# A block of patch embedding, linear attention and quantised feed-forward: a scale read where it was made, single planes at the end, and products of zeros

## The chip, the cores and the metric

The kernel runs on one core of one Trainium2 chip. The metric is the device time of one execution in microseconds (us), as the median of several executions. A profiled execution gives the trace that is read here.

## The reference, cut to what matters

The input is 128 images, each cut into 16 patches of 768 numbers, so 2048 tokens. They pass through a two-layer embedding, an attention block with a decaying state and a quantised feed-forward part, with a layer norm behind each block.

```python
h = _L0_tok_ref(x, W1, b1, W2, b2)             # silu between two linear layers, 768 -> 256 -> 256
h = _layernorm(h + _L0_attn_ref(h, ...))       # five learned mixes of h and its shift; state over 16 tokens
h = _layernorm(h + _L0_ffn_ref(h, w1, conv_w, conv_b, w2))

def act_quant(x):                              # a scale for each token: largest size in its row
    scale = 127.0 / clip(max(abs(x), axis=-1), 1e-05)
    return clip(round(x * scale), -128, 127) / scale

# feed-forward: 256 -> 1024, convolution over three tokens, silu, 1024 -> 256
h = bit_linear(x, w1); h = depthwise_conv1d(h, conv_w, conv_b); h = silu(h); h = bit_linear(h, w2)
```

The second `bit_linear` needs the largest size of each token over all 1024 hidden numbers before the first of them can be rounded.

## The kernel before, in words

The tokens are taken in four pieces (0 to 3) of 512, each in four tiles of 128. All four pieces pass through the same steps. There is one table, `ORDER`, of steps such as `conv3.2`, step `conv3` of piece 2, and every engine runs its own steps in the order of that table. A step waits by semaphores for the steps whose results it reads, so what stands behind a waiting step on the same engine waits too. `BANKS` gives each result of TensorE one of the eight banks of its result memory. A step that begins to write a bank waits until the last reader of that bank is done.

The steps that matter here, in the order in which a piece passes through them. The number behind a name is a half of the tokens, a half of the features, or a plane.

- `m..`, `em..`, `pm..`: the five mixes w, k, r, v, g. TensorE's product, VectorE's addition and product (L901), GpSimd's addition (L1131). `w1`, `w2`, `k`, `r`, `v`, `g` are the projections of them.
- `kda` to `kdd`, `a0` to `a3`, `at`, `sa`, `sb`, `o`: the products over pairs of tokens and the weighted sums; `eo`, `ov`, `pw`, `n`: the norm of each head (L985 is `n`).
- `t`: transposes back to features (L524); `et`: their bias and scale on ScalarE; `yg`: times the gate on VectorE (L993); `yh`, `y`: residual and output projection in one bank (L546).
- `l`, `lr`, `nb`, `ln`: layer norm (statistics on VectorE, the power on GpSimd at L1148, the rest on ScalarE); `am`: largest size; `xq`: rounded values (L770); `qt`, `eqt`: their transposes.
- `u`: the first feed-forward product (L575), `eu` its evacuation, `tu`: transposes (L584), giving eight planes of 128 features by 512 tokens; `c`: the middle tap on ScalarE (L797); `conv`: the two outer taps on VectorE (L1048, L1051).
- `silu` (L806), `ab` (the sizes, L815) by pairs of planes on ScalarE; `big1` to `big3`: the running largest of two pairs on VectorE (L1061); `bf`: the larger of the two planes left (L1066); `mx`: transposed on TensorE (L591), `emx`: the largest of each token (L1071).
- `sc2`: scale and its inverse, three short operations; `s2`: TensorE spreads the scale over all partitions into a bank (L564); `es2`: ScalarE copies that bank into `S2` (a part of `xw`); `ys`: VectorE multiplies two planes by it (L1085); `yr`: ScalarE rounds them (L824); `fs`, `fa`: the second product (L600, L606).
- `ef`, `bs`, `rr`, `nd`, `fin`: inverse scale with residual (L1092), statistics, GpSimd's power (L1148), shift, and the last norm on ScalarE (L762); then the store.

`xq` of a piece writes the tile `xw`. Its last users are then `big3` and, through `S2`, `ys3` of the piece before, and `to_whole` waits for `ys3`:

```python
            def to_whole(half, it):
                act.wait_ge(*made(f"am{half}", it))
                if it:
                    act.wait_ge(*made("ys3", it - 1))
```

## Time and profile before

| | |
|---|---|
| Median of 3 executions | 300.48 us (299.03 to 301.94) |
| Profiled execution, its time | 298.06 us |
| Profiled execution, its span in the trace | 296.2 us |
| TensorE busy | 255.5 us, 86% of the span |
| VectorE busy | 230.8 us, 78% |
| ScalarE busy | 183.1 us, 62% |
| GpSimd busy | 78.9 us, 27% |
| Mean granted clock of TensorE | 0.953 of full |

The span is what the trace covers. The profiled execution's own time lies 1.86 us above it. Shares of busy time are means over stages that differ: a stage in which TensorE is always busy stands beside one in which it waits for ten microseconds.

### The profile page before, as it was taken

To read this page: it belongs to the slowest core of one execution; us is meant where nothing else is said; L and a number is where in the kernel's file an instruction comes from. 1 tells how busy PE (TensorE), PEld (TensorE's weight loads), DVE (VectorE), ACT (ScalarE), POOL (GpSimd) and SP (SyncE) were. 2 spreads that over 40 slices of the span, in tenths; PEclk is the share of its full clock that TensorE was granted. 3 is DMA by queue.
4 is the path that set the end of the run, shared out by engine and by line. 5 is a ranking of instruction groups with operands and counts; after the bars stand their busy time and mean duration, and the time that the engine had idled before them with its cause. 6 is when DMAs were issued, how large, how long until landed. Compare 5 with 4: busy or idle time off the path is not lost.

```text
span 296.2 us, 4098 instructions
## 1 busy us (share of the span) xinstructions
PE 255.5 (86%) x1311; PEld 146.9 (50%) x1311; DVE 230.8 (78%) x444; ACT 183.1 (62%) x287; POOL 78.9 (27%) x72
## 2 busy tenths in 40 slices
...
PEclk9999999999999999999999999999999977996577
...
DMA packets 5188, 13.67 MB, mean 46 GB/s; under 512 B 752, under 2 KB 2096, under 8 KB 4784
## 3 DMA queue, kind: packets, MB, share of 16 engines
...
## 4 chain that ended last, share of the span: by engine, by line
PE 74%; DVE 8%; issue 7%; ACT 6%; DMA 2%; ACTq 0%; POOLq 0%; POOL 0%; DVEq 0%
PE bank L374 20%; PE bank L387 14%; PE bank L474 5%; PE bank L546 5%; PE bank L575 4%; PE bank L606 4%; PE bank L584 4%; PE bank L514 4%; PE bank L492 3%; DMA tokw_sb<-in_tokw 2%; PE bank L428 1%; PE bank L412 1%; DVE tops L1061 1%; PE bank L451 1%; DVE y L1048 1%
## 5 line engine op out<-in xcount | busy, mean ns | idle before, releaser
L1131 POOL TENSOR_TENSOR mix<-mix,h 128x512 f32<-128x512 f32 x40 | 51.3, 1305 | 91.5 <-DVE mix L901 91.4
L387 PE MATMUL bank<-xT,tokw_sb 128*128 128x512 f32 x96 | 44.3, 601 | 0.1
L1148 POOL TENSOR_TENSOR rs<-mv,cst 128x2 f32<-128x2 f32 x16 | 13.4, 840 | 85.1 <-DVE mv L1002 84.9
L901 DVE SCALAR_TENSOR_TENSOR mix<-bank,col,delta 128x512 f32<-128x512 f32 x40 | 28.1, 743 | 4.3 <-PE bank L374 4.1
L374 PE MATMUL bank<-mix,attw_sb 128*128 128x512 f32 x64 | 29.8, 601 | 0.0
L387 PEld LDWEIGHTS bank<-xT,tokw_sb 128*128 128x128 f32 x96 | 17.6, 192 | 22.0 <-issue 18.9
L797 ACT ACTIVATE y<-bank,col 128x512 f32<-128x512 f32 x32 | 23.8, 776 | 0.3 <-PE bank L584 0.3
L1048 DVE SCALAR_TENSOR_TENSOR y<-bank,col,y 128x480 f32<-128x480 f32 x32 | 22.7, 710 | 1.6 <-ACT y L797 1.6
L1051 DVE SCALAR_TENSOR_TENSOR y<-bank,col,y 128x480 f32<-128x480 f32 x32 | 23.0, 718 | 1.1
L606 PE MATMUL bank<-w2q,y 128*128 128x256 f16 x128 | 18.8, 305 | 5.3 <-ACT y L824 5.3
L1141 POOL TENSOR_TENSOR ostd<-ovar,cst 128x8 f32<-128x8 f32 x8 | 13.1, 1643 | 36.5 <-DVE ovar L979 36.3
L648 ACT ACTIVATE ut<-bank,inv 128x512 f32<-128x512 f32 x32 | 20.6, 691 | 3.2 <-PE bank L575 3.2
L584 PE MATMUL bank<-cst,ut 128*128 128x128 f32 x128 | 18.2, 276 | 4.2 <-ACT ut L648 4.0
L881 DVE TENSOR_TENSOR delta<-h 128x480 f32<-128x480 f32 x8 | 5.2, 653 | 20.5 <-ACT h L648 20.5
L546 PE MATMUL bank<-attw_sb,og 128*128 128x256 f32 x64 | 16.7, 414 | 4.4 <-DVE og L993 4.4
L1085 DVE TENSOR_TENSOR y<-y,xw 128x1024 f32<-128x1024 f32 x16 | 18.7, 1219 | 2.0 <-ACT xw L648 2.0
L606 PEld LDWEIGHTS bank<-w2q,y 128*128 128x128 f16 x128 | 13.2, 110 | 13.9 <-ACT y L824 8.4
L584 PEld LDWEIGHTS bank<-cst,ut 128*128 128x128 f32 x128 | 14.5, 143 | 10.8 <-ACT ut L648 7.4
L824 ACT ACTIVATE y<-y 128x1024 f32<-128x1024 f32 x16 | 16.6, 1058 | 4.4 <-DVE y L1085 4.0
L374 PE MATMUL bank<-xpa,attw_sb 32*128 32x512 f32 x64 | 18.2, 629 | 0.0
L374 PEld LDWEIGHTS bank<-mix,attw_sb 128*128 128x128 f32 x64 | 11.5, 190 | 13.2 <-issue 12.6
L575 PE MATMUL bank<-w1q,xqT 128*128 128x512 bf16 x64 | 17.0, 380 | 1.1 <-ACT xqT L648 1.0
(127 smaller groups left out, 491.0 us busy)
## 6 DMA issues: line engine op xcount, KB each, us to landing
...
```

Source lines behind the costliest of these rows:

```text
L374: last = nc.tensor.matmul(ps(name, it)[0:rows, 0:TILES[it] * P], lhs[t], rhs[t], start=(t == 0), stop=(t == n - 1))
L387: last = nc.tensor.matmul(ps(f"z{j}", it)[:, 0:c], tokw_sb[:, t, j * P:(j + 1) * P], xT[:, t, 0:c], start=(t == 0), stop=(t == KT - 1))
L546: last = nc.tensor.matmul(ps(f"y{half}", it)[:, q * D:(q + 1) * D], og[:, j, cut], w("wo", j), start=False, stop=(q == 1 and j == 1))
L575: last = nc.tensor.matmul(ps(f"u{job}", it)[:, :], xqT[:, j, n * P:(n + 1) * P], w1q[:, j, part * CH:(part + 1) * CH], start=(j == 0), sto ...
L584: last = nc.tensor.transpose(ps(f"tu{m}", it)[:, n * P:(n + 1) * P], ut[:, n, m * P:(m + 1) * P], ident)
L606: last = nc.tensor.matmul(ps(f"f{n // 2}", it)[:, (n % 2) * D:(n % 2 + 1) * D], yq[:, m, n * P:(n + 1) * P], w2q[:, m, :], start=False, st ...
L648: nc.scalar.activation(dst, s, func, bias=bias, scale=scale).then_inc(made(name, it)[0], 1)
L797: nc.scalar.activation(y[:, m, 0:c], ps(f"tu{m}", it)[:, 0:c], ACT.Identity, bias=col[:, C_CB + m:C_CB + m + 1], scale=col[:, C_CW + 3 * m ...
L901: nc.vector.scalar_tensor_tensor(out=mix[:, 2 * PLANE[name] + j, 0:t], in0=ps(f"m{name}{j}", it)[:, 0:t], scalar=col[:, c:c + 1], in1=delt ...
L1048: nc.vector.scalar_tensor_tensor(out=c3[:, :, 1:L], in0=u3[:, :, 0:L - 1], scalar=col[:, c:c + 1], in1=c3[:, :, 1:L], op0=ALU.mult, op1=AL ...
L1051: nc.vector.scalar_tensor_tensor(out=c3[:, :, 0:L - 1], in0=u3[:, :, 1:L], scalar=col[:, c + 2:c + 3], in1=c3[:, :, 0:L - 1], op0=ALU.mult ...
L1131: nc.gpsimd.tensor_tensor(mix[:, n, 0:c], mix[:, n, 0:c], h0s[it % 2][:, j, 0:c], ALU.add).then_inc(made(f"pm{name}{j}", it)[0], 1)
```

## The change

Four things are done.

- **The scale stays in its bank.** `es2` and `S2` go. `ys` reads the bank that `s2` wrote. `sc2` signals after the reciprocal, ahead of the inverse scale, which has a semaphore of its own that `ef` waits for. `xq` of a piece waits for `big3` of the piece before and no longer for `ys3`.
- **The last piece ends otherwise.** Its planes 6 and 7 get silu singly (`sj6`, `sj7`), are transposed by TensorE (`tq6`, `tq7`), and VectorE takes each token's largest size straight from the bank (`rm6`, `rm7`). There is no `ab3`, no `big3`. `amx` takes the largest of three numbers. Scaling and rounding of these planes are single too (`yx`, `yz`). The last norm is one VectorE operation for each tile (`fl`, subtract and multiply) in place of `nd` and ScalarE's `fin`.
- **Products of zeros** (`hot0` to `hot5`: 5, 5, 5, 3, 4 and 6 products of 128 x 512) stand between TensorE's steps at the end of the last piece, in a bank that nobody reads.
- **The whole table** `ORDER`, and `BANKS` with it, is written anew for all pieces.

```diff
+HOT = (5, 5, 5, 3, 4, 6)
...
-za0.0 za1.0 z1.0 z0.0 ez1.0 ez0.0 za0.1 h0.0 h1.0 eh0.0 d0.0 x0.0 za1.1 eh1.0 d1.0 x1.0 xa.0 cen.0 xb.0 exa.0 mwk0.0 exb.0 mwk1.0 emw0.0 z0.1 emw1.0
+za0.0 za1.0 z0.0 z1.0 ez0.0 ez1.0 za0.1 h1.0 h0.0 eh1.0 d1.0 x1.0 za1.1 eh0.0 d0.0 x0.0 xa.0 cen.0 xb.0 exa.0 mwk0.0 exb.0 idb.0 mwk1.0 emk0.0 emw0.0
...
+hot0.3 ab1.3 c6.3 big1.3 hot1.3 silu2.3 conv6.3 c7.3 ab2.3 conv7.3 hot2.3 sj6.3 big2.3 tq6.3 sj7.3 tq7.3 bf.3 hot3.3 rm7.3 mx.3 rm6.3 fs.3 emx.3
+hot4.3 amx.3 sc2.3 nd1.2 nd0.2 sl.3 fin0.2 hot5.3 ys0.3 ys1.3 yr0.3 ys2.3 yr1.3 fa0.3 fa1.3 yx6.3 yr2.3 fa2.3 yx7.3 fa3.3 yz6.3 fa4.3 yz7.3 fa5.3
+fin1.2 fa6.3 fa7.3 ef1.3 bs1.3 ef0.3 rr1.3 fl1.3 bs0.3 rr0.3 fl0.3
...
-            def spread_scale(job, scale, scaled, it):
-                pe.wait_ge(*last_made(scaled, it))
+            def spread_scale(job, it):
+                pe.wait_ge(*made("sc2", it))
...
+            def plane_to_tokens(m, it):
+                pe.wait_ge(*made(f"sj{m}", it))
+                begin(f"tq{m}", it)
+                for n in range(TILES[it]):
+                    last = nc.tensor.transpose(ps(f"tq{m}", it)[:, n * P:(n + 1) * P], y[:, m, n * P:(n + 1) * P], ident)
+                over(last, f"tq{m}", it)
+
+            def keep_busy(n, it):
+
+                if n < 4:
+                    pe.wait_ge(*made(f"conv{n + 4}", it))
+                if n == 0:
+                    begin("hot", it)
+                for _ in range(HOT[n]):
+                    last = nc.tensor.matmul(ps("hot", it)[:, :], zerob[:, :], zerob[:, :].unsqueeze(1).to_broadcast([P, NT, P]), start=True, stop=True)
+                over(last, f"hot{n}", it)
...
             def to_whole(half, it):
                 act.wait_ge(*made(f"am{half}", it))
                 if it:
-                    act.wait_ge(*made("ys3", it - 1))
+                    act.wait_ge(*made("big3", it - 1))
...
-            def es2(it):
-                if it:
-                    act.wait_ge(*last_made("ys", it - 1))
-                evac("s2", "es2", it, S2[:, 0:TILES[it] * P], ACT.Copy)
...
+            def one_silu(m, it):
+                plane = y[:, m, 0:TILES[it] * P]
+                act.wait_ge(*made(f"conv{m}", it))
+                nc.scalar.activation(plane, plane, ACT.Silu).then_inc(made(f"sj{m}", it)[0], 1)
...
+            def plane_largest(m, it):
+                n = TILES[it]
+                dve.wait_ge(*made(f"tq{m}", it))
+                nc.vector.tensor_reduce(am3[:, 0:n, m - 6], ps(f"tq{m}", it)[:, 0:n * P].rearrange("p (n c) -> p n c", n=n), AX.X, ALU.max,
+                                        apply_absolute_value=True).then_inc(made(f"rm{m}", it)[0], 1)
+
+            def amx(it):
+                n = TILES[it]
+                dve.wait_ge(*made("emx", it))
+                for m in (6, 7):
+                    dve.wait_ge(*made(f"rm{m}", it))
+                nc.vector.tensor_reduce(am2[:, 0:n], am3[:, 0:n, :], AX.X, ALU.max).then_inc(made("amx", it)[0], 1)
...
+                nc.vector.reciprocal(sc2[:, cut], am2[:, cut]).then_inc(signal, 1)
+                nc.vector.tensor_scalar(inv2[:, cut], am2[:, cut], wmean[:, 1:2], None, ALU.mult).then_inc(inv2_made, 1)
...
-                nc.vector.tensor_tensor(planes, planes, S2[:, 0:c].unsqueeze(1).to_broadcast([P, 2, c]), ALU.mult).then_inc(made(f"ys{two}", it)[0], 1)
+                nc.vector.tensor_tensor(planes, planes, ps(job, it)[:, 0:c].unsqueeze(1).to_broadcast([P, 2, c]), ALU.mult).then_inc(made(f"ys{two}", it)[0], 1)
...
+            def last_norm(half, it):
+                dve.wait_ge(*made(f"rr{half}", it))
+                for n in (2 * half, 2 * half + 1):
+                    r = h1s[it % 2][:, n, :]
+                    last = nc.vector.tensor_scalar(r, r, mv2[:, n, 0:1], rs2[:, n:n + 1], ALU.subtract, ALU.mult)
+                last.then_inc(made(f"fl{half}", it)[0], 1)
```

What the change does to the order is shown at three places, where the rows are the built instructions in the order of their engine. First TensorE (PE) at the end of piece 3, from the last transposes `tu` on: before, and then after the change. The rows with `tops` are `mx`, those with `sc` are `s2` or `sl`, `colsum` is `fs`, and `w2q` is `fa`.

```order
L584 MATMUL bank<-cst,ut 128x128 x16
L591 MATMUL bank<-cst,tops 128x128 x4
L564 MATMUL bank<-cst,sc 128x128 x4
L600 MATMUL bank<-colsum,lessw 128x512 x2
L606 MATMUL bank<-w2q,y 128x256 x32
```

```order
L586 MATMUL bank<-cst,ut 128x128 x16
L610 MATMUL bank<-zerob 128x512 x15
L600 MATMUL bank<-cst,y 128x128 x8
L610 MATMUL bank<-zerob 128x512 x3
L593 MATMUL bank<-cst,tops 128x128 x4
L619 MATMUL bank<-colsum,lessw 128x512 x2
L610 MATMUL bank<-zerob 128x512 x4
L566 MATMUL bank<-cst,sc 128x128 x4
L610 MATMUL bank<-zerob 128x512 x6
L625 MATMUL bank<-w2q,y 128x256 x32
```

The transposes of the two planes and 28 products of zeros now stand between the last `tu` and the first `fa`, and `fs` has moved ahead of the spreading of the scale.

Second ScalarE (ACT) where piece 3's layer norm (`h_1`, from a bank) meets piece 2's scaling: before, and then after. The rows with `y<-y` are `yr.2`, `xw<-h_1` is `xq.3`, `xqT` is `eqt.3`, `ut` is `eu.3`, and `xw<-bank` is `es2.2`.

```order
L754 ACTIVATE h_1<-bank,nb,rs 128x256 x2
L648 ACTIVATE xw<-bank 128x512
L754 ACTIVATE h_1<-bank,nb,rs 128x256 x2
L824 ACTIVATE y<-y 128x1024 x3
L770 ACTIVATE xw<-h_1,sc 128x256 x2
L824 ACTIVATE y<-y 128x1024
L770 ACTIVATE xw<-h_1,sc 128x256 x2
L648 ACTIVATE xqT<-bank 128x2x256 x2
L648 ACTIVATE ut<-bank,inv 128x512 x5
```

```order
L773 ACTIVATE h_1<-bank,nb,rs 128x256 x4
L789 ACTIVATE xw<-h_1,sc 128x256 x2
L843 ACTIVATE y<-y 128x1024
L667 ACTIVATE xqT<-bank 128x2x256
L843 ACTIVATE y<-y 128x1024 x3
L789 ACTIVATE xw<-h_1,sc 128x256 x2
L667 ACTIVATE ut<-bank,inv 128x512
L667 ACTIVATE xqT<-bank 128x2x256
L667 ACTIVATE ut<-bank,inv 128x512 x4
```

The first `xq.3` has moved ahead of all four `yr.2`, and the row of `es2.2` is gone.

Third GpSimd (POOL) from piece 2's mixes (`h_0`) to the end of piece 3's (`h_1`): before, and then after. The rows with `rs` are `lr` of piece 2 first and then `rr` of piece 1.

```order
L1131 TENSOR_TENSOR mix<-mix,h_0 128x512 x3
L1141 TENSOR_TENSOR ostd<-ovar,cst 128x8 x2
L1148 TENSOR_TENSOR rs<-mv,cst 128x2 x2
L1131 TENSOR_TENSOR mix<-mix,h_1 128x512 x8
L1148 TENSOR_TENSOR rs<-mv,cst 128x2
L1131 TENSOR_TENSOR mix<-mix,h_1 128x512 x2
```

```order
L1186 TENSOR_TENSOR mix<-mix,h_0 128x512 x10
L1196 TENSOR_TENSOR ostd<-ovar,cst 128x8 x2
L1186 TENSOR_TENSOR mix<-mix,h_1 128x512 x4
L1203 TENSOR_TENSOR rs<-mv,cst 128x2
L1186 TENSOR_TENSOR mix<-mix,h_1 128x512 x4
L1203 TENSOR_TENSOR rs<-mv,cst 128x2
L1186 TENSOR_TENSOR mix<-mix,h_1 128x512
```

The two `lr.2` stood ahead of all mixes of piece 3, and now stand behind four of them and eight of them.

## Rows read from the trace of the kernel before

**Rows 1.** The page: TensorE's busy time, granted clock in 40 slices, GpSimd's largest group.

```profile
PE 255.5 (86%) x1311; PEld 146.9 (50%) x1311; DVE 230.8 (78%) x444; ACT 183.1 (62%) x287; POOL 78.9 (27%) x72
...
PEclk9999999999999999999999999999999977996577
...
L1131 POOL TENSOR_TENSOR mix<-mix,h 128x512 f32<-128x512 f32 x40 | 51.3, 1305 | 91.5 <-DVE mix L901 91.4
```

**Rows 2.** Windows: stretch and length, busy time of PE, PEld, DVE, ACT, POOL; clock; DMA.

```profile
120.00:180.00 60.00, 59.62 (x331) 35.49 (x330) 56.27 (x111) 45.62 (x72) 19.44 (x16) 1.00 0.02 5
180.00:220.00 40.00, 36.22 (x220) 20.16 (x218) 37.94 (x82) 27.87 (x46) 14.58 (x12) 1.00 0.04 15
```

**Rows 3.** Timeline of TensorE: start, length, count; in brackets idle time and releaser.

```profile
0.99 4.02 PE L362 MATMUL bank<-zerob 128*128 128x512 bf16 x9 [0.99 <-POOL zerob L1123]
...
207.67 2.76 PE L575 MATMUL bank<-w1q,xqT 128*128 128x512 bf16 x12 [1.01 <-ACT xqT L648]
```

**Rows 4.** Timeline, all engines, from piece 3's attention to its first plane.

```profile
229.11 0.68 DVE L985 TENSOR_TENSOR og<-bank,ostd 128x512 f32<-128x512 f32 x1
...
231.82 1.10 PE L524 MATMUL bank<-cst,og 128*128 128x128 f32 x8
...
234.58 0.77 ACT L648 ACTIVATE og<-bank,col 128x512 f32<-128x512 f32 x1
...
235.86 0.69 DVE L993 TENSOR_TENSOR og<-og,sg 128x512 f32<-128x512 f32 x1
...
236.60 5.41 PE L546 MATMUL bank<-attw_sb,og 128*128 128x256 f32 x16 [3.68 <-DVE og L993]
...
245.94 4.63 DVE L1085 TENSOR_TENSOR y<-y,xw 128x1024 f32<-128x1024 f32 x4 [0.20 <-ACT xw L648]
...
250.66 0.91 ACT L770 ACTIVATE xw<-h,sc 128x256 f32<-128x256 f32 x2
...
257.92 1.45 ACT L797 ACTIVATE y<-bank,col 128x512 f32<-128x512 f32 x2 [0.34 <-PE bank L584]
```

**Rows 5.** Timeline: the second half of piece 3's last convolution on VectorE.

```profile
270.43 0.72 DVE L1051 SCALAR_TENSOR_TENSOR y<-bank,col,y 128x480 f32<-128x480 f32 x1
```

**Rows 6.** Windows of one microsecond, columns as in Rows 2.

```profile
238.00:239.00 1.00, 1.00 (x4) 0.76 (x3) 0.96 (x2) 0.00 (x0) 0.00 (x0) 0.50 0.00 0
268.00:269.00 1.00, 0.00 (x0) 0.00 (x0) 0.92 (x2) 1.00 (x2) 0.00 (x0) 0.60 0.00 0
286.00:287.00 1.00, 1.00 (x12) 0.89 (x10) 0.00 (x0) 0.00 (x0) 0.00 (x0) 1.00 0.00 0
```

**Rows 7.** Timeline, all engines, from piece 3's last convolution to the last norm.

```profile
273.58 1.23 DVE L1061 TENSOR_TENSOR tops<-tops,xw 128x1024 f32<-128x1024 f32 x1 [1.18 <-ACT xw L815]
...
274.84 0.69 DVE L1066 TENSOR_TENSOR tops<-tops 128x512 f32<-128x512 f32 x1
...
275.59 1.12 PE L591 MATMUL bank<-cst,tops 128*128 128x128 f32 x4 [10.97 <-DVE tops L1066]
276.75 0.69 DVE L1071 TENSOR_REDUCE am<-bank 128x4 f32<-128x512 f32 x1 [1.21 <-PE bank L591]
...
278.03 1.12 PE L564 MATMUL bank<-cst,sc 128*128 128x128 f32 x4 [1.32 <-DVE inv L1027]
...
279.24 0.60 ACT L648 ACTIVATE xw<-bank 128x512 f32<-128x512 f32 x1 [4.71 <-PE bank L564]
...
279.87 4.63 DVE L1085 TENSOR_TENSOR y<-y,xw 128x1024 f32<-128x1024 f32 x4 [1.84 <-ACT xw L648]
281.13 4.46 ACT L824 ACTIVATE y<-y 128x1024 f32<-128x1024 f32 x4 [0.31 <-DVE y L1085]
282.24 5.13 PE L606 MATMUL bank<-w2q,y 128*128 128x256 f16 x32 [2.24 <-ACT y L824]
287.41 0.88 DVE L1092 SCALAR_TENSOR_TENSOR h<-bank,inv,h 128x256 f32<-128x256 f32 x2 [2.91 <-PE bank L606]
...
292.68 1.09 ACT L762 ACTIVATE h<-h,nb,rs 128x256 f32<-128x256 f32 x2 [1.03 <-DVE nb L1006]
```

More of the change, by code:

```diff
@@ L59 @@
-emg0.1 u7.0 ea.1 emg1.1 tu3.0 eu7.0 conv1.0 pmg1.1 at.1 c3.0 tu4.0 eat.1 pmg0.1 conv2.0 tu5.0 sb.1 h0.2 sa.1 silu0.0 tu6.0 conv3.0 o1.1 c4.0 c5.0
-conv4.0 c6.0 g1.1 silu1.0 conv5.0 eo1.1 o0.1 eg1.1 ov1.1 ab1.0 conv6.0 pw1.1 ab0.0 tu7.0 h1.2 eo0.1 big1.0 c7.0 silu2.0 ov0.1 g0.1 n1.1 pw0.1 eh1.2
-conv7.0 ab2.0 za0.3 eg0.1 n0.1 silu3.0 big2.0 eh0.2 t0.1 d1.2 ab3.0 t1.1 x1.2 za1.3 et0.1 big3.0 et1.1 yg1.1 bf.0 yh.1 yg0.1 mx.0 d0.2 y0.1 emx.0
-sc2.0 x0.2 s2.0 l0.1 xb.2 es2.0 ys0.0 xa.2 lr0.1 yr0.0 ys1.0 fs.0 exa.2 y1.1 exb.2 ys2.0 yr1.0 fa0.0 ys3.0 yr2.0 fa1.0 fa2.0 l1.1 yr3.0 fa3.0 mwk0.2
```

110 lines of the change are left out of this document (62 added, 48 removed).

## The prediction

> **What bounds the kernel now.** I read the page first, then windows along the span, then the timeline where TensorE begins to wait. The page gives TensorE 255.5 of 296.2 us, and its granted clock is full until late, then low in the last quarter [rows 1]. The windows say where it is the bound: from 120 to 180 us it is busy for 59.62 of 60, from 180 to 220 for 36.22 of 40. VectorE is busy in the same two stretches for 56.27 and 37.94 [rows 2]. So up to about 220 us two engines are nearly full, and another order of the same work can only fill or open gaps. TensorE's gaps there add up to 0.38 + 3.78 = 4.2 us; the largest that I found is a wait of 1.01 us for `eqt` at 207.67 [rows 3].
>
> After that the chain of waits leaves TensorE. Piece 3's transposes `t` end at 231.82 + 1.10 = 232.92. TensorE then waits 3.68 us for the gates, and `y`, 16 instructions, takes 5.41 us [rows 4], in part at a granted clock of 0.50, the 1.2 GHz level [rows 6]. Piece 2's scaling starts at 245.94, piece 3's `xq` at 250.66 and its first plane at 257.92 [rows 4]. The last convolution ends at 270.43 + 0.72 = 271.15 [rows 5]. I call this point C. From C nothing overlaps: `big3`, `bf`, `mx`, `emx`, three short operations, `s2`, `es2`, `ys`, `yr`, the last products, and the last norm stand one behind the other [rows 7]. TensorE has been idle for 10.97 us when `mx` starts, the clock has begun to fall in the window from 268 to 269, and four transposes take 1.12 us [rows 6, 7], against 1.10 us for eight at 231.82 [rows 4].
>
> **The end, from C.** Now it takes 296.2 - 271.15 = 25.05 us, in three parts.
>
> *C to the first `ys`*, now 279.87 - 271.15 = 8.72. After the change `silu3`, `ab3` and `big3` are gone. VectorE goes on at C with `big2` (1.23, as `big3`) and `bf` (0.69), then `rm7` and `rm6` (0.69 each, as `emx`, the same shape), `emx` (0.69), and three short operations (`amx`, the clip, the reciprocal). Three short ones now take, with the hand-over, 278.03 - 276.75 - 0.69 = 0.59 [rows 7]. The inverse scale falls behind the signal. Then `sl` at full clock, half of the eight transposes, so 0.55 to 0.66 [rows 4]; I take 0.65. With 0.1 for hand-overs: 1.23 + 0.69 + 1.38 + 0.69 + 0.59 + 0.65 + 0.1 = 5.3, a gain of **3.4**. What hides the added work: `sj6` runs before C, `sj7` behind it (0.60, as ScalarE's other 128 x 512 [rows 7]), `tq7` takes 0.65, so `rm7` has its bank by C + 1.4 and VectorE comes to it at C + 1.9. `mx` runs under `rm7` and `rm6`, behind `hot3`. `fs` and `hot4` run under `emx` and the short ones: 4 x 0.22 at the pace of the 512-column products at 207.67, 2.76 / 12 [rows 3], and the two of `fs`. The cover holds only at full clock.
>
> *The first `ys` to `ef`*, now 287.41 - 279.87 = 7.54. `ys` pairs take 4.63 / 4 = 1.16 and `yr` pairs 4.46 / 4 = 1.12 [rows 7]; halves of them, 0.60 to 0.64, pay a start each. Three pairs and two singles end on ScalarE 5.7 us after the first `ys`, and now it is 281.13 + 4.46 - 279.87 = 5.72, so nothing is gained there. But today eight products are left after that and end 1.8 us later, the first of them at the low clock; after the change four are left, at full clock, where the window from 286 to 287 touches 12 [rows 6]: about 0.7 with the way through the engine. Gain **1.1**.
>
> *`ef` to the end*, now 8.79. One VectorE operation a tile replaces the shift and ScalarE's 1.09 for two tiles. For two such tiles I have the 0.88 of `ef`, which reads a bank, as an upper bound, and half of a 128 x 512 operation each, 0.35, as the lower [rows 7]. But `fl` of the first half now stands on VectorE ahead of the statistics of the second. I take 0.1 gained, between 0.4 lost and 0.7 gained. The sum of the end is **4.6**, between 3 and 5.5.
>
> *Reading the scale from its bank.* In the trace `n`, 512 numbers with one operand in a bank, takes 0.68, and the gate, 512 with both in the other memory, 0.69 [rows 4]. So I count nothing for `ys` reading a bank. The Trainium skill says otherwise: its page "VectorE: DVE Perf Modes", in the section on the TRN2 errata, gives an operation from PSUM 62 cycles more of fixed cost than one from SBUF, and its rules for kernel authors advise a copy first where many operations follow. By it five multiplications would cost an estimated 5 x 0.065 = 0.32 us and the end would gain 4.3. The two rows disagree with it, and no row has this very operation.
>
> **From `t` to C**, now 271.15 - 232.92 = 38.23. `et1` and `et0` now stand next to each other on ScalarE. Today the second starts at 234.58, behind a size of piece 2, and the second gate at 235.86. With both evacuations (0.77) back to back, two gates (0.69) end 2.2 us after `t`, not 3.63, so `y` starts 1.4 us sooner, and with so short a gap probably at full clock, saving another 1.5 of its 5.41 (two thirds of it ran at half rate) [rows 4, 6]. That does not reach piece 2's `ys` in full: `conv7.2`, `big2.2` and `big3.2` now stand behind the gates on VectorE, 0.72 x 2 + 1.23 x 2 = 3.9 us [rows 5, 7], of which one `big` stood there before. Gains of 2.9 from `y` and 0.63 from `es2` (279.24 to 279.87 for its twin [rows 7]) against some 2.9 of VectorE: `ys.2` starts about 12.6 after `t`, now 13.02. Here `xq.3` starts too, since it waits for `am` and no longer for the last `ys`. Now it starts 17.74 after `t`, and from it to the first plane ScalarE needs 257.92 - 250.66 = 7.26, with one of the four `yr` [rows 4]. The other three `yr` come into this stretch, 3 x 1.12, so the first plane starts at 12.6 + 7.26 + 3.4 = 23.2, now 25.0: 1.8 gained. ScalarE and VectorE then share eight planes as now, but `big1` stands ahead of `conv6` and waits for `ab1`, some 0.5. So C comes **1.3** sooner after `t`; bounds 0 and 2.5.
>
> **Up to `t`.** The same products stand ahead of `t` on TensorE, and 2.9 us less work on VectorE (two convolutions of piece 2 moved behind it). So only gaps count. If a quarter of the 4.2 us is filled, **1.0** is gained; all of it would be 4.2. The loss has no bound from a row; as much idle time again as the windows show is 4.2, and I take 3 for it. The removal of `es2` in pieces 0 to 2 takes 0.60 us each off ScalarE, which waits there anyway.
>
> **Sum.** 4.6 + 1.3 + 1.0 = 6.9 us. The profiled execution took 298.06, 1.86 above its span; the median of the three is 300.48, 2.42 above that. I take the difference off the median: **293.6**. A measurement of this kernel tells about 1%, 3 us, from no change.
>
> **Rivals.**
>
> *The middle opens.* The new table makes TensorE wait 3 us more before `t`, and the end pays: 300.48 - 4.6 - 1.3 + 3.0 = 297.6. For it: VectorE is so full there [rows 2] that any delay reaches TensorE. Against: it has less to do ahead of `t`. Chance 0.12.
>
> *The zeros run cold.* The 28 products stand in TensorE's queue ahead of `mx`, `sl` and `fa`. At the low level one takes 0.447 (4.02 / 9 at the start of the program [rows 3]). Then `hot2` ends at C + 0.9, `tq6` and `tq7` at 1.12 each, `hot3` and `mx` at C + 5.6, `hot4` holds `sl` until C + 9.4 where I have 5.2, and `hot5` holds the last products until the end is 7.3 us later: 300.9. Against: each `hot` follows the one before within 1.5 us by the convolution's pace, and the nine zeros at the start were followed by a full clock [rows 1]. Chance 0.04.
>
> *GpSimd holds piece 2 back, and the kernel is slower.* `lr0.2` now stands on GpSimd behind four mixes of piece 3 and `lr1.2` behind eight; before they stood ahead of all. A mix takes 1.305 [rows 1]. The layer norm of piece 2 frees the bank that `mgg.3` writes, and behind `mgg.3` TensorE's queue holds all of piece 1's `fa` and piece 2's `u`. If TensorE has nothing else by then, it stands for 4 x 1.305 = 5.2 us, twice that if `lr1.2` holds `u.2` in the same way: 10.4 against the 5.9 of the end and of `t` to C, so 305.0. It decides from a stall of 5.9 on. Against: some 9 us of TensorE's own work stand between `y0.2` and `mgg.3` in the table, by my count of the projections of piece 3. Chance 0.09.
>
> **Chances and range.** The forecast, a gain of over 1%, has 0.75; within 1% are the first two rivals, 0.16; slower 0.09. The low end takes the filled middle and the best end, 300.48 - 5.5 - 1.3 - 4.2 = 289.5; the high end covers the opened middle and half of the cold zeros' cost, 299.5.
>
> **What would show it.** In the new profile: no clock below full between the last `tu` and `mx`; four transposes of `sl` in about 0.65; the first `ys` of piece 3 some 5.3 after C, `ef` 6.4 after that; `y.3` in less than 4.5 us; `xq.3` ahead of the first `yr.2`; a TensorE gap in the middle no longer than now. It is wrong if `ys` from the bank takes much over 1.16 a pair, if a bank's reader holds TensorE anywhere before 220 us, or if `tq` or `hot` stand before `mx` with VectorE waiting.

## The result and the profile after

| | before | after |
|---|---|---|
| Median of 12 executions each | 300.23 us (298.33 to 302.00) | 301.96 us (300.66 to 306.12) |
| Profiled execution, time and span | 298.06, 296.2 us | 301.78, 299.9 us |
| TensorE, VectorE busy | 255.5, 230.8 us | 266.0, 234.1 us |
| Mean granted clock | 0.953 | 0.956 |

The ratio of after to before is 1.0062, with an interval from 1.0034 to 1.009: slower by 0.6%, where 293.6 us was forecast. The end from C shrank by the sum foretold; everything before it grew. In the two profiled executions:

| stretch | before | after | difference | forecast |
|---|---|---|---|---|
| up to the end of piece 3's `t` | 232.92 | 239.05 | +6.13 | -1.0 |
| `t` to C, the end of the last convolution | 38.23 | 40.37 | +2.14 | -1.3 |
| C to the first `ys` | 8.72 | 5.02 | -3.70 | -3.4 |
| first `ys` to `ef` | 7.54 | 6.59 | -0.95 | -1.1 |
| `ef` to the end of the span | 8.79 | 8.87 | +0.08 | -0.1 |

The sum is +3.70, the difference of the spans. The profiled execution of before was one of its fastest, 298.06 us against a median of 300.23, so this sum is larger than the 1.73 us between the medians. First the page of the changed kernel, the lines that answer to [rows 1].

```profile
PE 266.0 (89%) x1347; PEld 149.9 (50%) x1347; DVE 234.1 (78%) x449; ACT 179.3 (60%) x280; POOL 81.1 (27%) x72
...
PEclk9999999999999999999799999999999976697995
...
L1186 POOL TENSOR_TENSOR mix<-mix,h 128x512 f32<-128x512 f32 x40 | 54.2, 1378 | 61.3 <-DVE mix L925 61.2
```

TensorE's 10.5 us more are in the main 36 instructions more: 28 products of zeros and 8 transposes, which take 8.5 us. The clock row has a 7 in the 20th slice, 142 to 150 us, where before it was full; another dip, 7, 6 and 6, lies at 240 to 262, and a third, a 7, at 270 to 277.

Now windows of 20 and 40 us, columns as in [rows 2]: of the kernel before, then of the changed one.

```profile
140.00:160.00 20.00, 19.97 (x105) 9.70 (x103) 18.00 (x38) 14.21 (x24) 10.09 (x9) 1.00 0.00 1
```

```profile
140.00:160.00 20.00, 18.87 (x72) 8.02 (x71) 13.19 (x31) 10.39 (x20) 12.50 (x11) 0.91 0.04 14
...
180.00:220.00 40.00, 35.40 (x196) 20.16 (x195) 38.37 (x67) 27.16 (x43) 17.48 (x13) 1.00 0.01 1
```

VectorE, busy for 18.00 of the 20 us from 140 on, is now busy for 13.19. From 160 to 240 it is busy for 76.54 of the 80 us, before for 74.98, so it has little room to make good what it misses. The timelines of GpSimd and VectorE show what it waits for, first before, then after; the rows are GpSimd's first mix of piece 2, and the first of piece 2's pairs.

```profile
137.00 1.26 POOL L1131 TENSOR_TENSOR mix<-mix,h 128x512 f32<-128x512 f32 x1 [1.36 <-DVE mix L901]
...
151.74 1.15 DVE L910 SCALAR_TENSOR_TENSOR pair<-kT,col,rT 128x512 f32<-128x512 f32 x1
```

```profile
144.15 11.22 POOL L1186 TENSOR_TENSOR mix<-mix,h 128x512 f32<-128x512 f32 x9 [1.11 <-DVE mix L925]
...
150.82 2.07 DVE L925 SCALAR_TENSOR_TENSOR mix<-bank,col,delta 128x512 f32<-128x512 f32 x3 [2.27 <-PE bank L430]
157.16 1.15 DVE L934 SCALAR_TENSOR_TENSOR pair<-kT,col,rT 128x512 f32<-128x512 f32 x1 [4.27 <-ACT kT L667]
```

In the new table piece 0's `ef` and `bs` and piece 1's `am` stand ahead of piece 2's mixes on VectorE. GpSimd begins the mixes 7 us later and does nine in a row, and on TensorE `h0.3` and `mgg.2` stand ahead of the projections `w1`, `r` and `k`. VectorE waits 2.27 and 4.27 us, and the pairs start 5.4 us later. TensorE's timeline has the same debt as waits, in brackets, and one window shows the clock behind the first of them.

```profile
144.22 1.82 PE L376 MATMUL bank<-xpa,attw_sb 32*128 32x512 f32 x4 [1.13 <-DVE mix L925]
145.97 2.85 PE L376 MATMUL bank<-hs,tokw_sb 128*128 128x512 f32 x4
148.75 1.91 PE L430 MATMUL bank<-xpb,wx2b_sb 64*128 64x256 f32 x8
...
174.06 1.97 PE L516 MATMUL bank<-v,ax 128*128 128x64 f32 x16 [1.46 <-DVE ax L998]
...
200.92 0.66 PE L593 MATMUL bank<-cst,tops 128*128 128x128 f32 x4 [1.71 <-DVE tops L1090]
...
237.99 1.06 PE L526 MATMUL bank<-cst,og 128*128 128x128 f32 x8 [1.33 <-DVE og L1009]
241.66 5.41 PE L548 MATMUL bank<-attw_sb,og 128*128 128x256 f32 x16 [2.60 <-DVE og L1017]
```

```profile
147.00:150.00 3.00, 3.00 (x9) 1.33 (x9) 1.55 (x2) 0.69 (x1) 3.00 (x3) 0.50 0.00 0
...
249.00:260.00 11.00, 8.85 (x40) 5.42 (x41) 7.90 (x18) 8.87 (x14) 0.50 (x1) 0.53 0.00 0
```

`mrv0.2`, `sa.2`, `mx.1` and `t.3` wait 5.63 us together; all waits of TensorE up to `t.3` are 9.4 us, before some 4.4. The first of them is for a bank: in the new `BANKS` `mr0.2` follows `mr1.2` in bank 2, and VectorE comes to `emr1.2`, its first mix of the piece, only at 143.33. At 147 the clock falls to the 1.2 GHz level, and `h0.3` takes 2.85 us. `y.3` takes 5.41 us, as before, though the gates came 1.07 us closer to `t`. A second low stretch, at 0.53, covers piece 2's second product from 249 to 260, and a third, at 0.60 from 269 to 273, the last transposes `tu`.

Last the end of piece 3, all engines, the rows that answer to [rows 5, 7].

```profile
264.54 0.78 ACT L811 ACTIVATE y<-bank,col 128x512 f32<-128x512 f32 x1 [0.34 <-PE bank L586]
...
269.31 3.17 PE L586 MATMUL bank<-cst,ut 128*128 128x128 f32 x16 [2.10 <-ACT ut L667]
...
273.33 0.72 DVE L1072 SCALAR_TENSOR_TENSOR y<-bank,col,y 128x480 f32<-128x480 f32 x1 [0.55 <-ACT y L811]
...
275.44 1.23 DVE L1085 TENSOR_TENSOR tops<-tops,xw 128x1024 f32<-128x1024 f32 x1 [0.63 <-ACT xw L834]
...
278.70 0.72 DVE L1075 SCALAR_TENSOR_TENSOR y<-bank,col,y 128x480 f32<-128x480 f32 x1
...
281.34 0.66 PE L593 MATMUL bank<-cst,tops 128*128 128x128 f32 x4
...
283.75 0.65 PE L566 MATMUL bank<-cst,sc 128*128 128x128 f32 x4 [0.26 <-DVE sc L1119]
...
284.44 3.49 DVE L1127 TENSOR_TENSOR y<-y,bank 128x1024 f32<-128x1024 f32 x3 [0.49 <-PE bank L566]
287.84 1.28 DVE L1132 TENSOR_TENSOR y<-y,bank 128x512 f32<-128x512 f32 x2
291.03 0.88 DVE L1140 SCALAR_TENSOR_TENSOR h<-bank,inv,h 128x256 f32<-128x256 f32 x2 [1.91 <-PE bank L625]
...
296.68 0.73 DVE L1163 TENSOR_SCALAR h<-h,mv,rs 128x256 f32<-128x256 f32 x2 [0.81 <-POOL rs L1203]
```

The first plane starts at 264.54, and C is 279.42. `mx` and `sl` take 0.66 and 0.65, as worked out for the full clock. Ahead of C VectorE waits twice that it did not wait before, for a plane, which ScalarE takes from the slow transposes, and for `ab1`.

### The profile page after: what moved, and what is told of

The parts are those of the page before. It is cut to its first block, busy times and chain, and to the rows that moved or that the text cites. A ratio compares the mean times of both kernels' runs of the same rounds, so it can differ in the third digit from the quotient of the medians.

```text
span 299.9 us, 4172 instructions
## 1 busy us (share of the span) xinstructions
PE 266.0 (89%) x1347; PEld 149.9 (50%) x1347; DVE 234.1 (78%) x449; ACT 179.3 (60%) x280; POOL 81.1 (27%) x72
## 4 chain that ended last, share of the span: by engine, by line
PE 63%; DVE 20%; ACT 8%; issue 7%; ACTq 0%; POOL 0%; POOLq 0%; DVEq 0%
PE bank L376 16%; PE bank L389 14%; PE bank L548 4%; PE bank L577 4%; PE bank L586 4%; DVE y L1127 4%; PE bank L476 4%; PE bank L494 3%; PE bank L516 2%; PE bank L625 2%; DVE y L1072 2%; PE bank L453 1%; PE bank L364 1%; PE bank L430 1%; DVE og L1017 1%
## 5 line engine op out<-in xcount | busy, mean ns | idle before, releaser
L1186 POOL TENSOR_TENSOR mix<-mix,h 128x512 f32<-128x512 f32 x40 | 54.2, 1378 | 61.3 <-DVE mix L925 61.2
L1203 POOL TENSOR_TENSOR rs<-mv,cst 128x2 f32<-128x2 f32 x16 | 12.4, 780 | 96.0 <-DVE mv L1026 95.9
L376 PE MATMUL bank<-mix,attw_sb 128*128 128x512 f32 x64 | 30.7, 605 | 0.3 <-ACT sg L667 0.2
L586 PE MATMUL bank<-cst,ut 128*128 128x128 f32 x128 | 19.4, 289 | 3.4 <-ACT ut L667 3.2
L586 PEld LDWEIGHTS bank<-cst,ut 128*128 128x128 f32 x128 | 15.6, 151 | 10.4 <-ACT ut L667 6.2
L843 ACT ACTIVATE y<-y 128x1024 f32<-128x1024 f32 x15 | 15.6, 1056 | 6.7 <-DVE y L1127 6.2
L577 PE MATMUL bank<-w1q,xqT 128*128 128x512 bf16 x64 | 18.4, 388 | 0.4 <-ACT ut L667 0.4
L1127 DVE TENSOR_TENSOR y<-y,bank 128x1024 f32<-128x1024 f32 x15 | 17.5, 1215 | 0.5 <-PE bank L566 0.5
L376 PE MATMUL bank<-xpa,attw_sb 32*128 32x512 f32 x64 | 16.7, 626 | 1.2 <-DVE mix L925 1.1
L667 ACT ACTIVATE hs<-bank,col 128x512 f32<-128x512 f32 x8 | 5.5, 687 | 20.3 <-PE bank L389 20.2
```

Source lines behind the costliest of these rows:

```text
L376: last = nc.tensor.matmul(ps(name, it)[0:rows, 0:TILES[it] * P], lhs[t], rhs[t], start=(t == 0), stop=(t == n - 1))
L577: last = nc.tensor.matmul(ps(f"u{job}", it)[:, :], xqT[:, j, n * P:(n + 1) * P], w1q[:, j, part * CH:(part + 1) * CH], start=(j == 0), sto ...
L586: last = nc.tensor.transpose(ps(f"tu{m}", it)[:, n * P:(n + 1) * P], ut[:, n, m * P:(m + 1) * P], ident)
L667: nc.scalar.activation(dst, s, func, bias=bias, scale=scale).then_inc(made(name, it)[0], 1)
L1127: nc.vector.tensor_tensor(planes, planes, ps(job, it)[:, 0:c].unsqueeze(1).to_broadcast([P, 2, c]), ALU.mult).then_inc(made(f"ys{two}", it ...
L1186: nc.gpsimd.tensor_tensor(mix[:, n, 0:c], mix[:, n, 0:c], h0s[it % 2][:, j, 0:c], ALU.add).then_inc(made(f"pm{name}{j}", it)[0], 1)
```

## The experiments

Each was timed with the kernel before on the same chip; ratios are to that. "Old order" and "new order" are the tables of before and after.

**1. The old order with the new end.** `ORDER` and `BANKS` of before up to `conv7.3`, the copy `es2` kept in pieces 0 to 2, and only the last piece's end new.

```diff
-emx.3 sc2.3 ... s2.3 es2.3 ys0.3 yr0.3 ...
+hot2.3 sj6.3 big2.3 tq6.3 sj7.3 tq7.3 bf.3 hot3.3 rm7.3 mx.3 rm6.3 fs.3 emx.3 hot4.3 amx.3 sc2.3 ... fl0.3
```

> The table and the banks of the kernel before up to the last convolution, with the copy of the scale kept in pieces 0 to 2; only the last piece ends as in the changed kernel (single planes, scale read from its bank, zeros, last norm on VectorE). Theory: the end is worth its 4.6 us wherever it stands, and the new table loses 8 ahead of it, so this is 295.5 us, ratio to before 0.985, with C (the end of the last convolution) within 0.5 of 271.15 us and 20.5 us from C to the end. Rival: the end is fast only because the new table hands it a VectorE and ScalarE that are further along, and on the old table it gains under 2 us, ratio above 0.993.

296.41 us, 0.9897 (0.984 to 0.9954). The end is worth about 3 us by itself, not the 4.6 of the theory and not the under 2 of the rival, and the loss is in the new order ahead of it. In this trace C is 272.63, 1.48 later than before, and C to the end of the span takes 294.6 - 272.63 = 21.97, where 20.5 was expected. `y.3` came out at 6.68 us, the slowest yet, and three zeros ahead of `mx` ran at the low clock (0.52 from 274 to 277) and delayed it.

```profile
236.73 6.68 PE L549 MATMUL bank<-attw_sb,og 128*128 128x256 f32 x16 [3.67 <-DVE og L1023]
...
274.73 1.48 PE L611 MATMUL bank<-zerob 128*128 128x512 bf16 x3
```

**2. The changed kernel without its zeros.**

```diff
-... conv5.3 hot0.3 ab1.3 c6.3 big1.3 hot1.3 ... hot5.3 ys0.3 ...
+... conv5.3 ab1.3 c6.3 big1.3 ... ys0.3 ...
```

> The changed kernel without the 28 products of zeros. Theory: the zeros hold the clock up through the end, and without them the transposes of planes and scale run at the 1.2 GHz level; four times 0.5 us and the last products make it 2 to 3 us slower than the changed kernel, 304 us, ratio to before 1.015. Rival: they do nothing there, or stand in the way of real steps; then it is at 302 us or below, ratio 1.006 or less.

304.07 us, 1.0187 (1.0106 to 1.0267), so 2.1 above the changed kernel by the medians and 1.1 by the spans. The timeline has the eight transposes `tq` at 2.12 us behind 6.65 us of idle time, and the last products at 5.26 where the zeros give 4.19. So the zeros pay, but not where the theory had them: the slow transposes cost next to nothing. C is 279.39 here, and C to the first `ys` takes 284.51 - 279.39 = 5.12, with the zeros 5.02; `sl` takes 0.65 in both. The traced difference lies in the last products: from the first `ys` to `ef` it is 7.66 here and 6.59 with the zeros.

```profile
279.10 2.12 PE L600 MATMUL bank<-cst,y 128*128 128x128 f32 x8 [6.65 <-ACT y L825]
...
283.82 0.65 PE L566 MATMUL bank<-cst,sc 128*128 128x128 f32 x4 [0.55 <-DVE sc L1119]
...
284.51 3.48 DVE L1127 TENSOR_TENSOR y<-y,bank 128x1024 f32<-128x1024 f32 x3 [0.49 <-PE bank L566]
...
286.88 5.26 PE L625 MATMUL bank<-w2q,y 128*128 128x256 f16 x32 [2.40 <-ACT y L843]
```

**3. The first, with the copy gone in all pieces.** Without `es2` the scale's bank stays taken until `ys3`; for a bank to be free, `fs.0` had to move behind `exa.2`, and four results stand in other banks than before.

```diff
-s2.0 es2.0 ... fs.0 exa.2
+s2.0 ... exa.2 fs.0
```

> As the first, but the scale is read from its bank in all four pieces, and the first step of the second product in piece 0 stands three steps later, since its bank is held longer; eight banks differ from the table before. Theory: the copy lies beside other work in pieces 0 to 2, except in piece 2, so 0.3 to 1 us less than the first run, 295 us, ratio 0.982. Rival: holding the scale's bank makes TensorE wait, and it is slower than the first run by 1 us or more.

296.77 us, 0.9908 (0.9876 to 0.9939): the same as the first within both intervals. The gain of 0.3 to 1 us is not seen, and neither is a loss; what the removal surely does is to hold a bank longer.

**4. Where in the table the loss is, from the old side.** Old order up to `y1.2` (some 186 us), new order behind, 23 results in other banks than before.

```diff
-... pmr1.3 w1.3 emr0.3 lr0.2 emv0.3 y1.2 ew1.3 pmk1.3 ab3.1 big3.1 k.3 ...
+... big3.1 y0.2 fin1.0 d0.3 bf.1 l0.2 mx.1 y1.2 x0.3 xa.3 xb.3 exa.3 mwk0.3 exb.3 emk0.3 mwk1.3 emw0.3 pmk0.3 ...
```

> The old table up to the output projection of piece 2, the new table's order for what is left, 23 banks placed anew. Theory: of the 6.1 us that the changed kernel is late at piece 3's transposes, 4.5 come from the stretch from 140 to 178 us, where piece 2's mixes meet piece 0's last norm, so this is 297 us, ratio 0.99. Rival: the loss comes from piece 3's mixes (layer norm of piece 2 behind them on GpSimd), after the cut; then it is at 301 us, ratio above 1.0.

303.02 us, 1.0127 (1.0064 to 1.019), no better than the changed kernel. The theory that most of the loss comes from 140 to 178 us fell. TensorE's timeline shows piece 3's mixes in one burst, as piece 2's were above, with a wait and then the low clock, 0.54 from 193 to 204. What the seam between the two orders adds is not known.

```profile
193.13 3.16 PE L376 MATMUL bank<-xpa,attw_sb 32*128 32x512 f32 x8 [0.84 <-DVE mix L925]
...
199.35 3.75 PE L376 MATMUL bank<-mix,attw_sb 128*128 128x512 f32 x4 [1.16 <-POOL mix L1186]
```

**5. And from the new side.** New order up to `y0.1` (some 130 us), old behind, new end, no copy, 40 results in other banks than in the changed kernel.

```diff
-... s2.0 y0.1 ys0.0 lr1.1 ys1.0 yr0.0 xa.2 ys2.0 yr1.0 fa0.0 nb1.1 yr2.0 ys3.0 ...
+... s2.0 y0.1 l0.1 xb.2 ys0.0 xa.2 lr0.1 yr0.0 ys1.0 exa.2 exb.2 ys2.0 yr1.0 fa0.0 ys3.0 ...
```

> The new order up to y0.1 (about 130 us into the span), the old order behind it up to the last convolution, the new end, the scale read from its bank in all pieces. Theory (the loss comes from the new order of piece 3, behind 140 us): the time is that of the old table without the copy, 296.8, within 1 us, and the waits of TensorE before t.3 add up to about the 4.4 us of the kernel before. Rival (part of the loss arises before piece 3): 298 to 300, with new waits ahead of 130 us.

305.67 us, 1.0182 (1.0109 to 1.0255), slower than either order whole. The theory fell: piece 2's mixes make TensorE wait 1.61 us at 143.62, and from 146 to 152 the clock is 0.51. Both lie behind the cut, where the order is the old one, so either the first part or the seam is to blame; this run does not tell which.

```profile
146.00:152.00 6.00, 5.83 (x20) 2.17 (x20) 3.44 (x9) 1.56 (x3) 3.84 (x4) 0.51 0.01 3
```

**6. One large product ahead of the wait at 144.** In the changed kernel `h0.3` (four products of 512 columns) moves ahead of `mrv0.2` and into another bank.

```diff
-emr1.2 mwk0.2 nd1.0 emw1.2 pmr1.2 fin1.0 mrv0.2 emw0.2 xq0.1 pmw1.2 emk1.2 h0.3 emr0.2
+emr1.2 mwk0.2 nd1.0 emw1.2 pmr1.2 fin1.0 h0.3 mrv0.2 emw0.2 xq0.1 pmw1.2 emk1.2 emr0.2
```

> The changed kernel with one step moved in the table: h0.3 (12 products of 512 columns, 1.88 us at full clock before) now stands ahead of mrv0.2 on TensorE, where the changed kernel waits 1.13 us at 144.22 and where its granted clock then reads 0.50 from 147 to 150. Theory (the wait among the short-row products of the mixes lets the clock fall, and this costs about 1 us for h0.3, 0.8 for mgg.3 and the wait itself): the clock stays full from 140 to 160, t.3 ends 1.5 to 2.7 us earlier, and the kernel takes 299 to 300.5. Rival (later waits take back what is gained here, since VectorE sets the pace there): the clock stays full, t.3 ends within 0.7 us of the changed kernel's, and the time stays at 302.

Single times 297.29, 301.16, 302.31 and 302.32, too far apart for a ratio. In the trace (of 301.16) the clock is full at 147 and the pairs start at 154.56, 2.6 us earlier. But `t.3` ends at 238.43, only 0.62 us earlier, as the rival had it and not the theory's 1.5 to 2.7. The wait at `sa.2` is still there, and now the clock falls behind this one, as the rows of TensorE and a window show. In the changed kernel the same 1.46 us had cost no clock.

```profile
171.46 1.97 PE L516 MATMUL bank<-v,ax 128*128 128x64 f32 x16 [1.46 <-DVE ax L998]
```

```profile
173.00:180.00 7.00, 7.00 (x31) 5.94 (x31) 6.34 (x10) 5.93 (x9) 2.93 (x2) 0.55 0.00 1
```

**7. Zeros at the gates, old order.** The first experiment's kernel with 25 more zeros: 11 behind `t.3`, 6 behind `mx.2`, 8 behind `fs.2`.

```diff
+MORE = {0: 11, 1: 6, 2: 8}
-... t0.3 ... mx.2 ... fs.2 ...
+... t0.3 zq0.3 ... mx.2 zq1.3 ... fs.2 zq2.3 ...
```

> The kernel of the old table with the new end (296.4 us), with 25 more products of zeros: 11 behind t.3, where TensorE waits for the gates, 6 behind mx.2 and 8 behind fs.2. Theory (y.3 took 6.68 us there and the products behind it were slow because the clock falls in the idle time ahead of them): y.3 takes 3.9 to 4.2, fa.2 runs at full clock, and the time is 292.5 to 294.5. Rival (VectorE and ScalarE set the pace from t.3 to the first plane, so TensorE's clock there is hidden): y.3 is fast, but the end of the last convolution moves by less than 0.7 us and the time stays within 1 us of 296.4. Second rival: zeros stand in the way of mx.2 or s2.2 and the time is 297 to 298.

294.18 us, 0.9797 (0.9753 to 0.9841). The theory held: `y.3` takes 3.72 us, from 233 to 262 the clock is full, and C is 269.96, 2.67 us earlier than in the first.

```profile
237.20 3.72 PE L551 MATMUL bank<-attw_sb,og 128*128 128x256 f32 x16 [1.30 <-DVE og L1031]
...
233.00:262.00 29.00, 22.01 (x132) 13.71 (x132) 23.66 (x57) 22.69 (x36) 2.79 (x4) 1.00 0.03 10
```

**8. The same, and no zeros ahead of `mx.3`.**

```diff
-HOT = (5, 5, 5, 3, 4, 6)
+HOT = (5, 5, 7, 0, 5, 6)
```

> As the kernel with zeros at the gates, and the zeros at the end placed anew: none directly ahead of mx.3, 7 in place of 5 behind the last convolution's first half, one more ahead of sl and none taken from the last group. Theory (in the old table with the new end, C to the first ys took 6.50 us and not the 5.02 of the changed kernel, because tq and mx ran at the low clock and three zeros stood ahead of mx): C to the first ys takes 5.0 to 5.5 and the time is about 1 us under its sister's. Rival (the larger group behind the convolution delays tq6, so the same time is lost there): the two kernels are within 0.5 us of each other.

292.93 us, 0.9766 (0.9724 to 0.9808), the fastest here and faster than both kernels. The reason given did not come true: C to the first `ys` takes 276.45 - 270.10 = 6.35 us, and 6.27 in its sister; without `hot3` the clock from 271 to 276 is 0.66. Now it is the five zeros ahead of `sl` that take 2.10 us, and VectorE waits 1.70 us for the bank. The spans are 291.9 and 291.7, so a difference between the two is not shown.

```profile
273.88 2.10 PE L613 MATMUL bank<-zerob 128*128 128x512 bf16 x5
...
276.45 3.48 DVE L1141 TENSOR_TENSOR y<-y,bank 128x1024 f32<-128x1024 f32 x3 [1.70 <-PE bank L569]
```

**9 and 10. Stretches put back.** In the changed kernel the table from `fs.0` to `kda.2` goes back into the old order, and in a second kernel also from `mwk0.3` to `kda.3`; 7 and 21 results stand in other banks than in the changed kernel.

```diff
-fs.0 l1.1 s2.0 y0.1 ys0.0 ... ef1.0 ef0.0 z1.3 exb.2 exa.2 bs1.0 ... mrv1.2 ... h0.3 ... mgg.2 ... k.2 ... kda.2
+y0.1 s2.0 l0.1 xb.2 ys0.0 ... exa.2 ... mwk0.2 ... ef1.0 ... mrv1.2 ... k.2 ... kda.2 ... mgg.2 ... h1.3 h0.3
```

> The changed kernel with one stretch of the table, from fs.0 to kda.2, put back into the order of before: piece 2's mixes then start behind the first products of piece 0's end and not behind all of it, and h0.3 and mgg.2 stand behind k.2 again. Theory (in the changed kernel GpSimd's first mix of piece 2 starts at 144.15 in place of 137.00, nine of them follow in a row, and VectorE stands idle 2.27 and 4.27 us before the pairs of piece 2, which start at 157.16 in place of 151.74; TensorE pays for this later, at sa, bf and n): the pairs start 3 to 5.5 us earlier, VectorE's idle time in 140 to 160 falls from 6.8 to below 3.5 us, t.3 ends 2.5 to 4 us earlier, and the time is 298 to 299.5. Rival (any seam between the two orders brings waits of its own, and what is gained at 157 is lost at piece 3's mixes): 301 to 304.

> The changed kernel with two stretches put back into the order of before: from fs.0 to kda.2, and from mwk0.3 to kda.3 (piece 3's mixes behind bf.1 and mx.1 again). Theory (the mixes in one burst are where both pieces lose): t.3 ends within 2 us of the 232.9 of before, and the time is 295.5 to 298. Rival (the loss is not in the mixes but spread over the table): no better than with piece 2's stretch alone, 299 or more.

312.38 us, 1.0432 (1.0393 to 1.0471), and 327.57, 1.0925 (1.0863 to 1.0988). Both theories fell, by far. In the first, GpSimd's first mix does start earlier, at 139.61, but the mixes then wait for VectorE, by 2.20 and 2.84 us on GpSimd: TensorE waits 1.86 us at 143.14, the clock is 0.52 for 14 us, and the pairs start at 160.22, later than ever.

```profile
144.00:158.00 14.00, 13.12 (x36) 4.98 (x37) 8.47 (x19) 4.51 (x8) 9.17 (x9) 0.52 0.00 1
```

These stretches of one order do not fit into the other. That the late mixes are where the debt begins is read from the trace; these runs do not show it.

**11. Zeros at four waits of the changed kernel.** 6 ahead of `mrv0.2`, 11 behind `t.3`, 6 behind `mx.2`, 8 behind `fs.2`.

```diff
+MORE = {0: 11, 1: 6, 2: 8, 3: 6}
-... mrv0.2 ... t0.3 ... mx.2 ... fs.2 ...
+... zq3.3 mrv0.2 ... t0.3 zq0.3 ... mx.2 zq1.3 ... fs.2 zq2.3 ...
```

> The changed kernel with 31 more products of zeros where TensorE waits ahead of a stretch at the low clock: 6 ahead of mrv0.2, 11 behind t.3, 6 behind mx.2, 8 behind fs.2. No other step moves. Theory (part of the loss is the clock): no window between 144 and 160 and none between t.3 and c0.3 below full, y.3 in 3.7 to 4.0 us and not 5.41, and the time is 297 to 299; what is left above the 292.9 of the old order with zeros is the loss by the order alone, 4 to 6 us. Rival (VectorE and ScalarE set the pace there, so the low clock is hidden): 301 to 302.

299.87 us, 1.0 (0.9958 to 1.0043), between the 297 to 299 of the theory and the 301 to 302 of the rival, with single times from 297.67 to 302.24. `y.3` takes 3.72 and the clock is full at 147. In the traced execution, of 301.84, it falls behind `sa.2` instead, and again behind `mx.1`, and `t.3` ends at 241.34, 2.29 us later than in the changed kernel:

```profile
172.15 2.60 PE L518 MATMUL bank<-v,ax 128*128 128x64 f32 x16 [1.46 <-DVE ax L1006]
```

```profile
174.00:183.00 9.00, 9.00 (x32) 6.56 (x31) 7.46 (x12) 6.99 (x10) 3.29 (x2) 0.50 0.00 1
204.00:207.00 3.00, 3.00 (x4) 1.07 (x5) 2.93 (x7) 2.11 (x3) 1.93 (x2) 0.50 0.00 0
```

**12. Zeros at these two waits as well**, 6 ahead of `sa.2` and 7 ahead of `mx.1`.

```diff
-... sa.2 ... mx.1 ...
+... zq4.3 sa.2 ... zq5.3 mx.1 ...
```

> The changed kernel with the 31 zeros of the run before (6 ahead of mrv0.2, 11 behind t.3, 6 behind mx.2, 8 behind fs.2) and 13 more: 6 ahead of sa.2 and 7 ahead of mx.1, the two waits of 1.46 and 1.71 us behind which the clock read 0.50 in that run, from 174 to 183 and from 204 to 207, though the same two waits had cost no clock in the changed kernel itself. Theory (the low clock before t.3 is a matter of these waits, and the loss by the order alone is what is left): no window from 140 to the end of t.3 below full, single times close together, 296 to 298, so the order costs 3 to 5 us against the 292.9 of the old order with zeros. Rival (the clock falls at some other wait, or VectorE's pace hides it): 299 to 302, as spread as before.

298.22 us, 0.9946 (0.9919 to 0.9973), single times within 2.2 us of each other; just above the range of the theory. The clock is full from 100 to 260 and falls once more from 264 to 269 (0.66), where the last transposes `tu` take 3.38 us. `t.3` ends at 236.08 + 1.06 = 237.14, still 4.22 later than before:

```profile
172.16 1.97 PE L518 MATMUL bank<-v,ax 128*128 128x64 f32 x16 [0.17 <-ACT ax L759]
...
236.08 1.06 PE L528 MATMUL bank<-cst,og 128*128 128x128 f32 x8 [1.32 <-DVE og L1017]
...
260.14 0.78 ACT L819 ACTIVATE y<-bank,col 128x512 f32<-128x512 f32 x1 [0.34 <-PE bank L588]
...
264.91 3.38 PE L588 MATMUL bank<-cst,ut 128*128 128x128 f32 x16 [2.10 <-ACT ut L675]
```

**13. Work in place of zeros.** As the twelfth, with `h0.3` ahead of `mrv0.2` and not the 6 zeros.

> As the changed kernel with the 44 zeros, but with h0.3 ahead of mrv0.2 in place of the 6 zeros there. Theory (h0.3 fills the wait with work that is needed anyway, so all that stands behind it comes about 1.3 us earlier): 0.5 to 1.5 us below its sister, 295 to 297. Rival (VectorE, which is nearly full from 157 to 240, sets the pace behind it): the two are within 0.5 us.

296.80 us, 0.9901 (0.9861 to 0.994), 1.4 under its sister, as the theory had it. `sa.2` starts 0.95 us earlier and `t.3` too; so what TensorE gains at 144 reaches the end, and VectorE does not hold it back. Here the last `tu` run at the full clock, 1.94 us for the same 16 transposes, but the spreading of piece 2's scale does not: from 247 to 251 the clock is 0.60.

```profile
171.21 1.97 PE L518 MATMUL bank<-v,ax 128*128 128x64 f32 x16 [0.16 <-ACT ax L759]
...
235.12 1.07 PE L528 MATMUL bank<-cst,og 128*128 128x128 f32 x8 [1.32 <-DVE og L1017]
...
265.13 1.94 PE L588 MATMUL bank<-cst,ut 128*128 128x128 f32 x16 [2.10 <-ACT ut L675]
```

## Why the prediction was wrong, step by step

**The end from C came out right in its sum**, 4.57 against 4.6, and in its largest part: 5.02 against 5.3 from C to the first `ys`. `tq` in 0.66, `sl` in 0.65, products at full clock, `ef` 6.59 after the first `ys` against 6.4. `fl` takes 0.73 for two tiles, between the two bounds, and the last part gave nothing. One part of the argument was wrong: "The cover holds only at full clock". Without the zeros (2) `tq` and `mx` are slow and VectorE, busy with `rm7` and `rm6`, does not wait for them, so the 3.4 need no zeros; the 1.1 of the next part do, since without them `ef` stands 7.66 after the first `ys`, no better than the 7.54 of before. In the old order (1) the end pays 3.08 (21.97 against 25.05).

**The scale from its bank** costs VectorE nothing that these rows show: four multiplications of piece 2 take 4.61 us, 4.63 before [rows 4].

```profile
252.19 4.61 DVE L1127 TENSOR_TENSOR y<-y,bank 128x1024 f32<-128x1024 f32 x4
```

The page "VectorE: DVE Perf Modes" of the Trainium skill, in its section on the TRN2 errata, gives each operation from PSUM 62 cycles more, an estimated 0.065 us; these rows do not show it. What I left out is the bank: in piece 2 it stays taken until the last `ys` at 256.80, 5.8 us from the start of `s2`, where before the copy freed it after 1.35, and in the third experiment `fs` had to move for it.

**"Up to `t`" is the step that failed.** I wrote that "only gaps count" and took a quarter of 4.2 us as filled. The products are the same, but the order opened gaps, and I read only the gaps that were there. The sign was that of the rival "the middle opens", whose 3 us were half of the 6.13. The runs split them. With the clock held full up to `t` (12), `t.3` still ends 4.2 us later: that is the order, and the waits that the 19 zeros ahead of `t.3` fill there were 1.13 + 1.46 + 1.71 = 4.3 us. The other 1.9 us are the granted clock, since 239.05 - 237.14 = 1.9; in this trace it is low up to `t` only behind the first of the three, from 147 to 150. Two of the signs of being wrong came true: TensorE's longest gap in the middle grew from 1.01 to 1.71 us, and a bank's reader, `emr1.2`, holds TensorE at 144. The argument against this rival, that VectorE "has less to do ahead of `t`", was beside the point: VectorE lacked inputs from 140 to 160, not time. The size of the loss depends on the trace of the old order: in two more of them (1, 3) `t.3` ends at 233.06 and 233.84, and `t` to C takes 39.57 and 39.39, with `y.3` at 6.68 and 6.69 us. Against these the changed kernel loses 5.2 to 6.0 up to `t` and 0.8 to 1.0 from `t` to C; less the 4.57 of the end that is 1.6 to 2.2, near the 1.73 between the medians.

**From `t` to C** the gates came closer, 2.61 in place of 3.68, near the 1.4 foretold. "With so short a gap probably at full clock" was wrong: `y.3` took 5.41 as before, and the low clock went on through `fa.2`, where the second `qt.3` stands behind it, so that the first plane comes 264.54 - 239.05 = 25.49 after `t`. With zeros in that gap, order unchanged (12), it comes 260.14 - 237.14 = 23.0 us after `t`, where 23.2 was forecast. So the mechanism was right and the clock was not. (The start of `ys.2` that leads there was added up loosely: 13.02 less the 0.63 that is left over is 12.4, not 12.6.) The step from the first plane to C grew by 1.65, from 13.23 to 14.88, where I added 0.5 for `big1`. Most of this too is the clock: with the last `tu` at the low clock it takes 14.88 here and 15.08 in (12); with these at the full clock it takes 13.96 in (11) and 13.95 in (13), so the order adds 0.7. No run has the full clock in both parts. Together, 23.0 and 13.95 make an estimated 36.95, and the forecast was 38.23 - 1.3 = 36.93, the old order with zeros (8) 36.62. So what the term missed is the granted clock, some 3.4 us of the 40.37.

**The rival on GpSimd** did not happen: TensorE has no wait for piece 2's layer norm at `mgg.3`, and only 0.74 us later on, at `qt0.2`. **The cold zeros** did not happen either in the changed kernel: behind 276 its clock is full. They did in the old order, where three zeros ahead of `mx` took 1.48 us (1) and five ahead of `sl` 2.10 (8), 0.49 and 0.42 each. That is near the 0.447 that I took, but its row does not show the low level: in the first 6 us of the span the granted clock reads 1.00.

**What stays open**: which steps of the new table would have to move for the pairs of piece 2 to start at 152 again. The stretches put back (9, 10) made it worse, and moving `h0.3` alone gives 1 us of the 4.2. That the late mixes of piece 2 start the loss is read from the trace and not shown by a run. The eighth kernel takes 21.80 us from C to the end, the changed one 20.48 with nearly the same steps from C on; whether it would come down without the zeros ahead of `sl`, as (2) suggests, was not tried.
